# Layer 3 of a four-layer graph network: one clamp for rows with one neighbour, another order of the row tiles, picks added up in PSUM, later casts

## The diff under test

A row with one neighbour gets the sign `side`; ScalarE multiplies z by it (`scaled`), and VectorE clamps the product between two numbers of the row in one tensor_scalar (`clamped`); the row's constant moves into `um`. ORDER now alternates: two tiles with one neighbour, then tiles with 8, 5 and 4 neighbours each followed by one with one neighbour, then the rest from 3 down to 2. ScalarE's order of lines, scalings, logarithms and exponentials is new. The three pieces of a pick are three matmuls that add up in PSUM, in three parts (PICKS), those for rows with one neighbour first. GpSimd waits for the thirteenth finished tile before it casts. The wide product runs over 15 instead of 16 row tiles, and its zero piece is not written any more. New buffers and semaphores are left out of the diff.

```diff
@@ -60,11 +60,19 @@
...
 SORTED = ALONE
+def several(n):
+    return sum(ORDER[m] < ALONE for m in range(n + 1))
+def lone(n):
+    return n + 1 - several(n)
 NOFF = tuple(ET + sum(KCAP[:t]) for t in range(ET))
 PAIRS = ET + sum(KCAP)
-PB = 10
-RB = -(-PAIRS // PB)
-ORDER = tuple(range(ALONE, ET)) + tuple(range(ALONE - 1, -1, -1))
+PICKS = (((ALONE, ET), (NOFF[ALONE], PAIRS)), ((0, ALONE), (ET, ET + 12)), ((ET + 12, NOFF[ALONE]),))
+ORDER = (10, 11, 0, 12, 1, 13, 2, 14, 3, 4, 5, 6, 7, 8, 9)
 FOUND_FIRST = 10
@@ -710,6 +725,7 @@
...
                                                  ).then_inc(at_gathered[t % 2], 16)
+                pool.wait_ge(u3_bank, ET - 2)
@@ -961,11 +977,20 @@
...
+            def scaled(n):
+                t = ORDER[n]
+                act.wait_ge(side_ready, 1)
+                if n >= 3:
+                    act.wait_ge(turn3, 4 * (n - 3) + 4)
+                nc.scalar.activation(Fl[n % 3][:, :], ZB[:, :], ACT.Copy,
+                                     scale=side[:, t - ALONE:t - ALONE + 1]).then_inc(scaled_ready, 1)
             drawn = [0]
-            def draw_lines(t):
-                for p in range(2, KCAP[t]):
+            def draw_lines(t, first, end):
+                for p in range(first, end):
                     m = drawn[0]
@@ -976,7 +1001,7 @@
...
-                act.wait_ge(f_ready, n - (ET - ALONE) + 1)
+                act.wait_ge(f_ready, several(n))
                 nc.scalar.activation(Fl[n % 3][:, :], Fl[n % 3][:, :], ACT.Ln).then_inc(ln_ready, 1)
@@ -988,14 +1013,22 @@
...
             def by_lists():
+                scaled(0)
+                scaled(1)
                 coefficients()
                 for n in range(ET):
-                    if n + 1 < ET:
-                        draw_lines(ORDER[n + 1])
+                    ahead = KCAP[ORDER[n + 1]] if n + 1 < ET else 1
+                    if ahead > 1:
+                        draw_lines(ORDER[n + 1], 2, min(4, ahead))
+                    elif 1 < n + 1 < ET:
+                        scaled(n + 1)
                     if KCAP[ORDER[n]] > 1:
                         logarithm(n)
-                    if n > 0:
+                    if n > 0 and KCAP[ORDER[n]] < 4:
                         exponential(n - 1)
+                    if ahead > 3:
+                        exponential(n)
+                        draw_lines(ORDER[n + 1], 4, ahead)
                 exponential(ET - 1)
@@ -1218,11 +1251,11 @@
...
-            def wide_part(pieces, number, t, first, end):
+            def wide_part(pieces, number, t, first, end, tiles=T):
...
                     last = nc.tensor.matmul(bank[WIDE[number][t % 3]][:, 0:2 * D], Ar[t % 4][:, kt, :], pieces[:, kt, :],
-                                            start=kt == 0, stop=kt == T - 1)
+                                            start=kt == 0, stop=kt == tiles - 1)
                 return last
@@ -1233,14 +1266,14 @@
...
-            def wide_rest(pieces, number, begun, turn=None, project=None, between=None):
+            def wide_rest(pieces, number, begun, turn=None, project=None, between=None, tiles=T):
...
                     tile_waits(number, t)
-                    wide_part(pieces, number, t, 0, T).then_inc(mm_bank, 1)
+                    wide_part(pieces, number, t, 0, tiles, tiles).then_inc(mm_bank, 1)
                     if between is not None and t in between:
@@ -1376,15 +1409,20 @@
...
                         last.then_inc(u_turned, 1)
+                wide_rest(pcs3, 3, 0)
...
                 pe.wait_ge(oh_ready, 1)
-                for c in range(RB):
-                    for m in range(min(PB, PAIRS - PB * c)):
-                        last = nc.tensor.matmul(bank[c][:, 3 * T * m:3 * T * m + 3 * T], OH[:, PB * c + m, :],
-                                                rp[:, :, :].rearrange("p h k -> p (h k)"), start=True, stop=True)
+                for b, ranges in enumerate(PICKS):
+                    at_col = 0
+                    for c0, c1 in ranges:
+                        for c in range(c0, c1):
+                            for k in range(3):
+                                last = nc.tensor.matmul(bank[5 + b][:, at_col:at_col + T], OH[:, c, :], rp[:, :, k],
+                                                        start=k == 0, stop=k == 2)
+                            at_col += T
                     last.then_inc(r_bank, 1)
@@ -1410,16 +1448,19 @@
...
                 for n in range(ET):
-                    pe.wait_ge(wl_ready, n + 1)
+                    if KCAP[ORDER[n]] > 1:
+                        pe.wait_ge(wl_ready, several(n))
+                    else:
+                        pe.wait_ge(clamped_ready, lone(n))
                     for c in range(4):
...
                     u_part(ET - 1, c)
+                wide_rest(pcs3, 3, 0, tiles=ET)
             choose(pe, 3, by_lists, over_all3)
-            wide_rest(pcs3, 3, 0)
@@ -1969,16 +2010,34 @@
...
-                for c in range(RB):
-                    n = min(PB, PAIRS - PB * c)
-                    cs = slice(PB * c, PB * c + n)
-                    dve.wait_ge(r_bank, c + 1)
-                    then(nc.vector.tensor_tensor(picked[c % 2][:, 0:n, :, :],
-                                                 bank[c][:, 0:3 * T * n].rearrange("p (c h k) -> p c h k", h=T, k=3),
-                                                 himask[:, cs, :].unsqueeze(3).to_broadcast([P, n, T, 3]), ALU.mult))
-                    then(nc.vector.tensor_reduce(Rg[:, cs], picked[c % 2][:, 0:n, :, :].rearrange("p c h k -> p c (h k)"), AX_X,
-                                                 ALU.add))
-                then(nc.vector.tensor_tensor(R[:, :], Rg[:, :], pen[:, :], ALU.add))
+                def picks_of(b):
+                    dve.wait_ge(r_bank, b + 1)
+                    at_col = 0
+                    for c0, c1 in PICKS[b]:
+                        n = c1 - c0
+                        then(nc.vector.tensor_tensor(
+                            picked[:, c0:c1, :], bank[5 + b][:, at_col:at_col + T * n].rearrange("p (c h) -> p c h", h=T),
+                            himask[:, c0:c1, :], ALU.mult))
+                        then(nc.vector.tensor_reduce(Rg[:, c0:c1], picked[:, c0:c1, :], AX_X, ALU.add))
+                        then(nc.vector.tensor_tensor(R[:, c0:c1], Rg[:, c0:c1], pen[:, c0:c1], ALU.add))
+                        at_col += T * n
+                picks_of(0)
+                lo = slice(ALONE, ET)
+                then(nc.vector.tensor_scalar(zti[:, lo], R[:, lo], -0.99, None, ALU.mult))
+                then(nc.vector.tensor_scalar(zt1[:, lo], R[:, NOFF[ALONE]:PAIRS], -0.99, None, ALU.mult))
+                then(nc.vector.tensor_tensor(side[:, :], zti[:, lo], zt1[:, lo], ALU.is_lt))
+                then(nc.vector.tensor_scalar(side[:, :], side[:, :], 2.0, -1.0, ALU.mult, ALU.add))
+                dve.sem_inc(side_ready, 1)
+                then(nc.vector.tensor_tensor(from1[:, :], side[:, :], zti[:, lo], ALU.mult))
+                then(nc.vector.tensor_tensor(to1[:, :], side[:, :], zt1[:, lo], ALU.mult))
+                then(nc.vector.tensor_tensor(far1[:, :], zti[:, lo], zt1[:, lo], ALU.max))
+                then(nc.vector.tensor_tensor(far1[:, :], side[:, :], far1[:, :], ALU.mult))
+                clamped(0)
+                clamped(1)
+                for b in (1, 2):
+                    picks_of(b)
                 for t0, t1 in CLASSES[:-1]:
@@ -1989,9 +2048,9 @@
...
                 then(nc.vector.tensor_tensor(um[:, :], R[:, 0:ET], R1[:, :], ALU.subtract))
+                then(nc.vector.tensor_tensor(um[:, lo], um[:, lo], far1[:, :], ALU.subtract))
                 dve.sem_inc(rs_ready, 1)
-                then(nc.vector.tensor_scalar(zti[:, :], R[:, 0:ET], -0.99, None, ALU.mult))
-                then(nc.vector.tensor_scalar(zt1[:, :].unsqueeze(2), Ro[:, :, 0:1], -0.99, None, ALU.mult))
+                then(nc.vector.tensor_scalar(zti[:, 0:ALONE], R[:, 0:ALONE], -0.99, None, ALU.mult))
@@ -2011,15 +2070,19 @@
...
+            def clamped(n):
+                k, f = ORDER[n] - ALONE, Fl[n % 3]
+                dve.wait_ge(scaled_ready, lone(n))
+                nc.vector.tensor_scalar(f[:, :], f[:, :], from1[:, k:k + 1], to1[:, k:k + 1], ALU.max,
+                                        ALU.min).then_inc(clamped_ready, 1)
             def sums(n):
...
                     dve.wait_ge(turn3, 4 * (n - 3) + 4)
-                if K == 1:
-                    then(nc.vector.tensor_scalar(f[:, :], ZB[:, :], zt1[:, t:t + 1], None, ALU.max))
-                    return
                 then(nc.vector.tensor_scalar(f[:, :], qB[:, :], LS[:, t, 1:2], LS[:, t, 0:1], ALU.add, ALU.max))
@@ -2033,8 +2096,7 @@
...
                 t, f = ORDER[n], Fl[n % 3]
-                if KCAP[t] > 1:
-                    dve.wait_ge(ln_ready, n - (ET - ALONE) + 1)
+                dve.wait_ge(ln_ready, several(n))
```

(30 more changed lines are left out.)

## The program it belongs to

```python
XW = X @ W                                   # X = relu(layernorm(x))
s_col = XW @ a[0, :128];  s_row = XW @ a[0, 128:]
Z1 = leaky_relu(s_row[:, None] + s_col[None, :], 0.01)
den = exp(Z1)
num = A @ den
att = where(num != 0, den / where(num != 0, num, 1), 0)
x = x + A @ (att @ XW)
```

## The kernel as it stood

| | before |
|---|---|
| time, median of 3 executions | 564.66 us (562.88 to 567.77) |
| profiled execution, its own time | 566.98 us |
| its span in the trace | 565.2 us |
| granted TensorE clock, mean of the span | 0.866 |
| TensorE busy | 428.0 us (76%) |
| VectorE busy | 431.4 us (76%) |
| ScalarE busy | 243.3 us (43%) |
| GpSimd busy | 115.5 us (20%) |
| from 430 to 511 us, VectorE busy, three of the windows | 19.23 of 20, 19.12 of 20, 19.90 of 21 us |

### One profiled run, no edit

How to read it: one execution, slowest core, us unless ns; L and a number is a source line. 1 busy time by engine, 2 the same in 40 slices (tenths; PEclk the granted TensorE clock), 3 DMA queues, 4 the chain that set the end, 5 groups by cost and what they waited for, 6 DMA issues and landing times.

```text
span 565.2 us, 10121 instructions
## 1 busy us (share of the span) xinstructions
PE 428.0 (76%) x3981; PEld 390.1 (69%) x3981; DVE 431.4 (76%) x877; ACT 243.3 (43%) x338; POOL 115.5 (20%) x110
## 2 busy tenths in 40 slices
PE   0498636799999989789799898712979766528996
PEld 0487626799898985456589888412979756528996
DVE  0968987889999997877887587469799999995011
ACT  1499810111111141313466565402356684684562
POOL 1203911000101000000344352036640000000240
PEclk9998556799899978999799999855898897777999
DMA  7679303333333300000001100055500000000011
GB/s 275 286 260 357 132 3 118 112 112 114 112 111 111 112 0 1 1 1 0 2 2 65 64 0 1 1 181 178 170 34 2 1 0 1 0 0 1 1 38 38
DMA packets 13027, 42.40 MB, mean 75 GB/s; under 512 B 1263, under 2 KB 4271, under 8 KB 10799
## 3 DMA queue, kind: packets, MB, share of 16 engines
q1 hardware_dynamic: 9839, 33.28, 16.4%
q0 software_dynamic: 2160, 7.87, 4.5%
q10 hardware_dynamic: 976, 0.59, 0.5%
HBM read 32.24 MB, written 9.48 MB: 74 GB/s over the span
## 4 chain that ended last, share of the span: by engine, by line
PE 45%; DVE 42%; issue 5%; ACT 3%; POOL 2%; DMA 2%; ACTq 0%; DVEq 0%; POOLq 0%
PE bank L1224 13%; PE bank L1145 8%; DVE near L1597 6%; DVE Fl L2027 6%; PE bank L1164 5%; DVE Fl L2038 4%; PE bank L1405 4%; DVE Fl L2030 4%; PE bank L1395 3%; PE bank L1147 3%; PE bank L1180 2%; DVE Fl L2023 2%; DMA a3B<-in_L_gnn_a 2%; DVE stats L1458 2%; DVE zc L1727 1%
## 5 line engine op out<-in xcount | busy, mean ns | idle before, releaser
L1224 PE MATMUL bank<-pcs,Ar 128*128 128x256 f32 x768 | 96.1, 287 | 7.3 <-DVEq L1490 4.1
L1224 PEld LDWEIGHTS bank<-pcs,Ar 128*128 128x128 f32 x768 | 93.5, 194 | 9.1 <-DVEq L1490 4.5
L634 POOL CAST Ar<-AT 128x2048 fp32r<-128x2048 bf16 x24 | 49.0, 2052 | 166.6 <-PE bank L1224 152.5
L1395 PE MATMUL bank<-ident,Fl 128*128 128x128 f32 x240 | 43.8, 317 | 50.7 <-DVE Fl L2038 50.7
L1145 PE MATMUL bank<-whp,G 128*128 128x136 bf16 x768 | 68.5, 235 | 11.4 <-DVE G L1713 11.4
L1405 PE MATMUL bank<-XW,aT 128*128 128x128 f32 x480 | 72.2, 301 | 0.7
L1395 PEld LDWEIGHTS bank<-ident,Fl 128*128 128x128 f32 x240 | 33.9, 165 | 52.9 <-DVE Fl L2038 52.9
L1405 PEld LDWEIGHTS bank<-XW,aT 128*128 128x128 f32 x480 | 67.1, 217 | 2.3 <-issue 2.1
L1145 PEld LDWEIGHTS bank<-whp,G 128*128 128x128 bf16 x768 | 59.9, 105 | 12.1 <-issue 7.9
L1727 DVE SCALAR_TENSOR_TENSOR zc<-rows,wc,ATc 128x128 f32<-128x128 f32 (+1 forms) x192 | 53.5, 348 | 8.7 <-ACT wc L807 5.7
L1147 PE MATMUL bank<-AT,G 128*128 (+1 forms) x256 | 59.2, 231 | 0.0
(11 more groups left out here) (251 smaller groups left out, 708.2 us busy)
## 6 DMA issues: line engine op xcount, KB each, us to landing
a<-in_adj SPq DMA_DIRECT2D x16, 1024.0 KB, 6.6
at_rows<-AT SPq DMA_DIRECT2D x16, 512.0 KB, 4.5
rows<-tau SPq DMA_DIRECT2D x16, 256.0 KB, 3.6
OH<-lo_rows SPq DMA_DIRECT2D x1, 1728.0 KB, 6.4
out<-X SPq DMA_DIRECT2D x4, 256.0 KB, 2.2
AT<-at_rows,idx POOLq DMA_INDIRECT x15, 5.3
W<-in_L_gnn_W ACTq DMA_DIRECT2D x1, 192.0 KB, 6.3
attB<-in_L_gnn_att_weight ACTq DMA_DIRECT2D x1, 128.0 KB, 4.8
```

Of the source, the lines that this page charges most:

```text
L634: nc.gpsimd.tensor_copy(Ar[t % 4][:, :, :], AT[:, :, t * P:t * P + P]).then_inc(ar_even, 1)
L1224: last = nc.tensor.matmul(bank[WIDE[number][t % 3]][:, 0:2 * D], Ar[t % 4][:, kt, :], pieces[:, kt, :], start=kt == 0, stop=kt == T - 1)
L1395: last = nc.tensor.transpose(bank[c][:, P * k:P * k + P], Fl[n % 3][:, BANK * c + P * k:BANK * c + P * k + P], ident[:, :])
```

## Expected

From the picks to the last wide product VectorE was taken to set the pace mostly, TensorE at the ends; 0.8 - 10.6 - 6 + 20 - 2 - 1.9 was put at +0.5 to +1.5 us, giving 566 us, range 556 to 574.

## Measured

The edit cost 1.1% of the run time.

| | before | after |
|---|---|---|
| time, median | 566.21 us (562.88 to 571.69) | 569.27 us (568.67 to 572.49) |
| ratio after/before, 95% interval | | 1.0108 (1.0073 to 1.0144) |
| profiled execution, its own time | 566.98 us | 568.67 us |
| its span in the trace | 565.2 us | 566.8 us |
| granted TensorE clock, mean of the span | 0.866 | 0.861 |

A forecast was written before the change was run, and what follows sets the result against it.

The forecast's parts named there:

- 20 us of new waits of VectorE: Heavy tiles: VectorE stands about 7, 8 and 5 us while exponentials ahead of lines and a scaling wait for TensorE; 20 us.
- within 1%: Whole kernel: time changes by no more than 1% either way; chance 0.49.
- slower by over 1%: Whole kernel: time rises by more than 1%; chance 0.29.
- the strongest way to another outcome: Heavy tiles: exponentials keep pace with VectorE's lines, 20 us of stalls nearly vanish, kernel near 548 us; faster by over 1%: 0.22.
- The forecast of the waits: VectorE stands about 7 us in the tile of 8 neighbours, 8 us in that of 5, 5 us before a later clamp.
- the fourth clamp: Place of the third forecast wait: VectorE stands 5 us, as its scaling is behind the same exponentials.
- cheaper clamps: Tiles with one neighbour behind the prologue: one tensor_scalar replaces that and a scalar_tensor_tensor, taking 10.6 us off VectorE.
- the waits between tiles with one neighbour and the cast moved away: Light tiles: waits between them and slowing beside the early GpSimd cast go, saving 6 us.
- forecast: 2 us less: End of the lists: with the light sums last, it should be some 2 us shorter.
- forecast: 1.9 us less: Wide product: 240 instead of 256 matmuls save a sixteenth of 30.98 us, 1.9 us.
- about 0.8 us later than before: Prologue: no gain from the first light tile; coefficients come about 0.8 us later with one more light tile finished.
- +0.5 to +1.5 us: Whole kernel: net sum of all savings and added waits, given as no change that matters.

## Afterwards

### Why the prediction was right, and where its sum was short

The forecast was 566 us, 556 to 574, with about no change as the likeliest case: savings of some 20 us eaten up by 20 us of new waits of VectorE. Measured were 569.27 us, 1.1% above the kernel before, so the mechanism and the range held. By this ratio (1.0108, 1.0073 to 1.0144) the time lies just outside "within 1%", the likeliest case (0.49), and in "slower by over 1%" (0.29).

**The main cause** of the outcome is the order of ScalarE's program. For a tile of four or more neighbours it draws two lines, then does the exponentials of two earlier tiles, which must wait for TensorE to turn and multiply them, and only then draws the other lines and scales z for the next clamp. VectorE uses a line in 2.3 us and then stands: 7.24 us in the tile of 8 neighbours, 8.59 us in that of 5 and 4.97 us ahead of the clamp behind the tile of 4 neighbours, 20.8 us in the trace. With ScalarE's order alone put back and all else of the change kept, the kernel took 547.74 us, 21.5 us less, 3% faster than before (ratio 0.9698, 0.9645 to 0.9751); a kernel without the waits had been put near 548 us, as the strongest way to another outcome. With the early exponentials kept at the tile of 8 neighbours only it took 554.68 us, and the trace became 15.0 us shorter, where the two waits that went make 13.6 us.

**The forecast of the waits**, 7, 8 and 5 us, was read from the order of the programs and from the time that TensorE needs for two tiles from an idle start (12.1 us in the trace of before). It met all three within 0.6 us; only the place of the third was miscounted, for it is not the fourth clamp but the fifth and last. In the changed kernel the same work (eight turns of a quarter tile and seven multiplies) took 12.8 us from 420.11 us, after 18.25 us with no matmul: on the chain that ended last the first multiply took 1.71 us, the seventh 0.89 us, and the granted clock was 0.58 from 403 to 420 us and 0.78 from there to 434 us. So part of this wait is TensorE at the lower of its two levels, 1.2 and 2.4 GHz: by an estimate from the pace at the stretch's end (0.44 us for a quarter's turn and 0.89 us for its multiply, of eight matmuls) it would have taken 9.8 us. The Trainium skill, "TensorE: Matmul & The Clock Gate", section "What's actually happening", says that the default state is throttled and that activity releases the throttle; the trace agrees, with 1.71 and then 0.89 us for eight matmuls of the same form.

**The gains** came about as reckoned, taken together. From VectorE's first tile behind the coefficients, the numbers per row (it starts at 390.83 us before, 389.86 us after) to the end of its last subtraction but one (511.29 and 517.31 us) 120.5 us passed before and 127.5 us after; the long waits are 20.8 of this and four small ones (0.72 and 0.45 us for logarithms, 0.43 us for a line, 0.49 us for TensorE) 2.1 us, so 15.9 us were saved there, where the forecast had 16.6 us: 10.6 us from cheaper clamps and 6 us from the waits between tiles with one neighbour and the cast moved away. Its 10.6 us are four pairs of 1.3 and 2.35 us before less three clamps after, since one more clamp is done ahead of this stretch. With the casts late, the operation that took 3.86 us beside one (L2030 before, L2093 after) takes 2.35 us in all ten tiles, and the first two casts take 3.73 us in place of 6.08 us. The Trainium skill, "SBUF — State Buffer", section "SBUF: two separate sides", says of the port pair that VectorE and GpSimd share that it is an exclusive lock, for which the later operation waits; the trace agrees that the two hold each other up, by 1.51 us for this operation. From that subtraction to the wide product 15.5 us passed in place of 17.6 us (forecast: 2 us less), and the wide product took 29.06 us in place of 30.98 us (forecast: 1.9 us less).

**The step that was mis-sized** is the prologue, the picks, the first clamps and the coefficients, which were forecast "about 0.8 us later than before". From the last piece of s_row (367.91 us before, 363.03 us after) to VectorE's first tile behind the coefficients the trace has 22.9 us before and 26.8 us after: 3.9 us later. The forecast has no term for a pause among the picks; but TensorE pauses for 3.55 us after 27 matmuls, three short of the first part, which the clamps wait for. With the ten picks of the rows with one neighbour put back to one matmul each, the part was done ahead of the pause, the prologue took 23.4 us, the whole trace became 3.4 us shorter, and the ratio to the kernel before fell from 1.0108 to 1.0038. The forecast wrote its sum as +0.5 to +1.5 us, but its terms make +0.3 us; the prologue adds 3.1 us to that, the four small waits 2.1 us, the long waits 0.8 us and the smaller gain 0.7 us. With 0.5 us less behind the lists that is the 6.5 us by which the two traces differ in this layer.

**Alternating the tiles** was never the trouble: with ScalarE's order and the order of the tiles put back the kernel took 557.32 us, 9.6 us more than with ScalarE's order alone put back. Seen from the kernel before (565.67 us beside these runs), clamps, late casts, picks and the shorter wide product bring 8.3 us, the alternation 9.6 us more, and ScalarE's order takes 21.5 us, more than both. In the traces, from the last piece of s_row on, the three are 7.8, 6.9 and 21.2 us.

### What to carry to other kernels

In one engine's program an operation that waits for a slow partner holds back what stands behind it: here ScalarE drew the third line of the tile of 5 neighbours at 433.44 us, behind eight exponentials that waited for TensorE, and VectorE stood for it for 8.59 us. Before an operation is moved forward in one engine's order, look at what stands behind it and who is waiting for that; here work for the busiest engine (the lines) has to come ahead of work for an engine with time to spare. When a change of several parts moves the time little, look for a large new wait beside large gains, by taking back the one part that made the wait: here 3% lay open.

### What the runs showed of the hardware that was not expected

In all five kernels with picks in 16 columns TensorE paused in the same place, after 27 matmuls, for 2.97 to 3.66 us, with nothing in the profile that it waited for, and also when ten of the 27 had 48 columns. The kernel before paused for 2.55 us, after 35. Where the pause falls decides whether VectorE sees it: with the ten picks ahead of it, VectorE's first tile behind the numbers per row came 3.4 us earlier. The traces point to the loading of code. In all six a transfer of 16 KB of the DMA queue that the profile calls instruction runs within the pause (at 368.80 us for 1.01 us in the changed kernel, whose pause ends at 371.17 us), and TensorE goes on 1.36 to 1.54 us after its end; the wait ahead of the first pick ends in the same way, about 1.5 us after such a transfer. That the transfer is the cause is not shown: no run moved the code.

The part of the program ahead of layer 3, in which all kernels have the same work, took 359.88 to 367.91 us, up to the last piece of s_row, in the six traces. In part this is the first transfer on the chain of waits. Of the kernel before:

```profile
2.75 10.43 DMA a3B<-in_L_gnn_a
```

Of the kernel after:

```profile
2.75 7.52 DMA a3B<-in_L_gnn_a
```

Spans of single traces are therefore no measure for a change of 1%; the stretch from one and the same instruction to the end is a better one.
